# Query and key projections with row-paired scores for a 64-wide attention layer, its norms by pairs and its output by batch

## What was changed

The folded matrices are gone. The weights wq and wk are transposed once (16 transposes in place of 16 matmuls of contraction 64), and queries and keys of a pair of batches are projected in eight chunks of two tiles (two heads to a tile of 128 rows). The scores of a head have contraction 64 and 128 columns; the two heads of a tile lie in rows 0 to 63 and 64 to 127 and write to different banks. The output projection is done batch by batch with tokens on the partitions, into bank 6, without copy and turn. The norms between the layers go by pairs of batches; layer 0's step loop ends two steps earlier for PE, DVE and ACT, and its last pieces stand between layer 1's first ones.

```diff
-        u_even = sb("u_even", [P, H, PAIR])
+        qk_even = sb("qk_even", [P, 2, NT, PAIR])
...
-        u_of = (u_even, km0[:, :, :].rearrange("p i (c k) -> p (i c) k", k=PAIR))
+        qk_of = (qk_even, km0[:, :, :].rearrange("p (a i) (c k) -> p a (i c) k", a=2, k=PAIR))
+        KIND = {"q": 0, "k": 1}
         v1 = v1all
         pT = probs[:, 2:4, :]
-
-        on1 = [resid[:, 2 * t:2 * t + 2, :] for t in range(4)] + \
-              [tok(wmat[:, t * 2 * P:(t + 1) * 2 * P]) for t in range(2)] + \
-              [xn[:, 4 + 2 * t:6 + 2 * t, :] for t in range(2)]
-        z1 = onorm[:, :, :].rearrange("p a q -> p (a q)")
+        on1 = (resid, kT[:, 0, :].rearrange("p (t q) -> p t q", q=P))
         a1 = mat("a1").rearrange("p (h n) -> p h n", n=P)
         kept = mat("a1").rearrange("p (w n) -> p w n", n=HALF)
         L1 = lambda what: sem(f"{what}_L1")
 
-        def pe_a1(e, g):
-
-            for t in range(4):
-                for h in range(2):
-                    r = slice(HD * h, HD * h + HD)
-                    k = 2 * (4 * g + t)
-                    mm = e.matmul(bank(2 * g + h)[:, bt(t)], a1[r, k + 1, :], a1[r, k, :],
-                                  start=True, stop=True)
+        def pe_a1(e, g, to):
+
+            for k in range(4):
+                mm = e.transpose(bank(to)[:, bt(k)], a1[:, 4 * g + k, :], identF[:, :])
             mm.then_inc(sem("a_mm"), 1)
 
-        def act_a1(e, g):
+        def act_a1(e, g, to):
             e.wait_ge(sem("a_mm"), g + 1)
-            e.copy(a1[:, 8 * g:8 * g + 8, :].rearrange("p (t h) n -> p h t n", h=2),
-                   psum[:, 2 * g:2 * g + 2, :].rearrange("p h (t n) -> p h t n", n=P)).then_inc(sem("a_out"), 1)
+            e.copy(a1[:, 4 * g:4 * g + 4, :], tok(bank(to))).then_inc(sem("a_out"), 1)
...
-        def pe_u1(e, i, g):
-            done = i * NT + g
-            if (i, g) == (1, 4):
-                e.wait_ge(sem("xnT_T1"), 2)
+        def chunk_at(i, name, c):
+            return 8 * i + 4 * (c // 2) + 2 * (name == "q") + c % 2
+
+        def chunk_bank(i, name, c):
+            return 7 if i else chunk_at(i, name, c) % 4
+
+        def pe_chunk(e, i, name, c):
+
+            n = chunk_at(i, name, c)
             if i:
-                e.wait_ge(L1("u_out"), done)
-            for h in range(2):
-                mm = e.matmul(bank(7 if i else g % 4)[:, 2 * h * P:2 * (h + 1) * P], a1[:, 2 * g + h, :],
-                              ctxT[:, 2 * i * P:2 * (i + 1) * P], start=True, stop=True)
-            mm.then_inc(L1("u_mm"), 1)
-
-        def act_u1(e, i, g):
-            e.wait_ge(L1("u_mm"), i * NT + g + 1)
-            e.copy(u_of[i % 2][:, 2 * g:2 * g + 2, :], bank(7 if i else g % 4).rearrange("p (h k) -> p h k", h=2))\
-             .then_inc(L1("u_out"), 1)
+                e.wait_ge(L1("c_out"), n)
+            if name == "q" and c == 0:
+                e.wait_ge(sem("xnT_T1"), i + 1)
+            if name == "k" and (i, c) in ((1, 2), (2, 0)):
+                e.wait_ge(sem("xnT_T1"), i + 2)
+            src = xnT if name == "q" else ctxT
+            for t in range(2):
+                mm = e.matmul(bank(chunk_bank(i, name, c))[:, t * PAIR:(t + 1) * PAIR],
+                              a1[:, 2 * (2 * c + t) + KIND[name], :], src[:, i * PAIR:(i + 1) * PAIR],
+                              start=True, stop=True)
+            mm.then_inc(L1("c_mm"), 1)
+
+        def act_chunk(e, i, name, c):
+            e.wait_ge(L1("c_mm"), chunk_at(i, name, c) + 1)
+            e.copy(qk_of[i % 2][:, KIND[name], 2 * c:2 * c + 2, :],
+                   bank(chunk_bank(i, name, c)).rearrange("p (t k) -> p t k", t=2)).then_inc(L1("c_out"), 1)
...
         def chunks(b):
             if b // 2 + 1 >= B // 2:
                 return [(), (), (), ()]
-            return [(4 * (b % 2) + n,) for n in range(4)]
+            c = 2 * (b % 2)
+            return [("k", c), ("k", c + 1), ("q", c), ("q", c + 1)]
 
         def pe_s1(e, b, half):
             i, bb = b // 2, b % 2
-            e.wait_ge(L1("u_out"), i * NT + 4 * half + 4 if b else NT)
+            e.wait_ge(L1("c_out"), chunk_at(i, "q", 2 * half + 1) + 1 if b else 6 + 2 * half)
             if b >= 1:
                 e.wait_ge(L1("exp_done"), 2 * b + half - 1)
-            for g in range(2):
-                h0 = 8 * half + 4 * g
-                mm = e.matmul(bank(2 * half + g), xnT[:, bt(b)], u_of[i % 2][:, h0:h0 + 4, bt(bb)],
-                              start=True, stop=True)
+            qk = qk_of[i % 2]
+            for t in range(4):
+                for pp in range(2):
+                    r = slice(HD * pp, HD * pp + HD)
+                    mm = e.matmul(bank(2 * half + pp)[:, bt(t)], qk[r, 0, 4 * half + t, bt(bb)],
+                                  qk[r, 1, 4 * half + t, bt(bb)], start=True, stop=True)
             mm.then_inc(L1("s_mm"), 1)
...
-            if b >= 2 and b % 2 == 0 and half == 0:
-                e.wait_ge(L1("z_read"), b // 2)
-            for s in range(8):
-                t, pp, h = s // 2, s % 2, 8 * half + s
-                mm = e.matmul(bank(6)[HD * pp:HD * pp + HD, bt(t)],
-                              v1[:, b, h * HD:(h + 1) * HD], pT[:, half, bt(s)],
-                              start=True, stop=True)
+            if half == 0:
+                if b:
+                    e.wait_ge(L1("z_read"), b)
+                else:
+                    e.wait_ge(sem("z_read"), B)
+            for t in range(4):
+                for pp in range(2):
+                    h = 8 * half + 2 * t + pp
+                    mm = e.matmul(bank(6)[HD * pp:HD * pp + HD, bt(t)],
+                                  v1[:, b, h * HD:(h + 1) * HD], pT[:, half, bt(4 * pp + t)],
+                                  start=True, stop=True)
             mm.then_inc(L1("pv_mm"), 1)
 
-        def z1_bank(i):
-            return bank(7 if i == B // 2 - 1 else 6)
-
-        def pe_z1(e, i, tiles=range(NT)):
-            e.wait_ge(L1("o_out"), 4 * (i + 1) - (tiles[-1] < NT - 1))
-            for t in tiles:
-                mm = e.matmul(z1_bank(i)[:, 0:2 * P], mat("o1")[:, bt(t)], on1[t],
+        def pe_z1(e, b):
+            e.wait_ge(L1("o_out"), 2 * b + 2)
+            for t in range(NT):
+                mm = e.matmul(bank(6)[:, 0:P], on1[b % 2][:, t, :], mat("o1")[:, bt(t)],
                               start=(t == 0), stop=(t == NT - 1))
-            if tiles[-1] == NT - 1:
-                mm.then_inc(L1("z_mm"), 1)
-
-        def pe_zturn1(e, i):
-            e.wait_ge(L1("z_out"), i + 1)
-            for bb in range(2):
-                mm = e.transpose(z1_bank(i)[:, bt(2 + bb)], z1[:, bt(bb)], identF[:, :])
-            mm.then_inc(L1("zt_mm"), 1)
+            mm.then_inc(L1("z_mm"), 1)
 
         def pe_l1(e, more):
-            pe_s1(e, 0, 0)
-            pe_s1(e, 0, 1)
             for b in range(B):
                 c = chunks(b)
+                i = b // 2 + 1
                 if b + 1 < B:
                     pe_s1(e, b + 1, 0)
-                if b >= 2 and b % 2 == 0:
-                    pe_z1(e, b // 2 - 1)
-                for g in c[0]:
-                    pe_u1(e, b // 2 + 1, g)
+                if b == 0:
+                    pe_z(e, B - 1)
+                else:
+                    pe_z1(e, b - 1)
+                if c[0]:
...
         def act_out1(e, b, half):
             e.wait_ge(L1("pv_mm"), 2 * b + half + 1)
-            if b >= 2 and b % 2 == 0:
-                e.wait_ge(L1("z_mm"), b // 2)
-            if b == 0 and half:
-                e.wait_ge(sem("turn_T1"), 2)
-            src = bank(6).rearrange("p (t q) -> p t q", q=P)
-            bb = b % 2
-            if half == 0:
-                to = resid[:, :, :].rearrange("p (t c) q -> p t c q", c=2)[:, :, bb, :]
-                e.copy(to, src).then_inc(L1("o_out"), 1)
-            else:
-                to = tok(wmat[:, 0:4 * P]).rearrange("p (t c) q -> p t c q", c=2)[:, :, bb, :]
-                e.copy(to, src[:, 0:2, :])
-                to = xn[:, 4:8, :].rearrange("p (t c) q -> p t c q", c=2)[:, :, bb, :]
-                e.copy(to, src[:, 2:4, :]).then_inc(L1("o_out"), 1)
-
-        def act_z1(e, i):
-            e.wait_ge(L1("z_mm"), i + 1)
-            if i >= 1:
-                e.wait_ge(L1("zt_mm"), i)
-            e.copy(z1, z1_bank(i)[:, 0:2 * P]).then_inc(L1("z_out"), 1)
+            if b >= 2:
+                e.wait_ge(L1("z_mm"), b - 1)
+            e.copy(on1[b % 2][:, 4 * half:4 * half + 4, :], tok(bank(6))).then_inc(L1("o_out"), 1)
...
-        def dve_z1(e, i):
-            e.wait_ge(L1("zt_mm"), i + 1)
-            xs = x[:, 2 * i:2 * i + 2, :]
-            e.tensor_tensor(xs, tok(z1_bank(i)[:, 2 * P:4 * P]), xs, ALU.add).then_inc(L1("z_read"), 1)
-            for b in (2 * i, 2 * i + 1):
-                dve_stats(e, "L1", b, L1("z_read"), i - b)
+        def dve_z1(e, b):
+            e.wait_ge(L1("z_mm"), b + 1)
```

(246 more changed lines are left out.)

21 lines of the change are left out of this document (7 added, 14 removed).

## The computation

```python
# end of layer 0
x = layer_norm(out + resid, ln_gamma, ln_beta)
# layer 1: wq, wk, wv are (128, 16*64), wo is (16*64, 128)
normed = x * rsqrt(mean(square(x)) + 1e-6) * norm_w
q = split_heads(normed @ wq)          # (b, 16, 128, 64)
k = split_heads(ctx @ wk)
v = split_heads(ctx @ wv)
scores = einsum("bhqd,bhkd->bhqk", q, k)
attn = softmax(scores)
out = einsum("bhqk,bhkd->bhqd", attn, v).reshape(b, 128, 1024)
x = x + out @ wo
```

## Where the time went without the edit

| what | value |
| --- | --- |
| median of 3 runs | 406.06 us (405.92 to 407.19) |
| the profiled execution: its time, its span | 407.1 us, 405.3 us |
| PE busy, share of the span | 355.5 us, 88% |
| DVE busy | 224.7 us, 55% |
| ACT busy | 198.0 us, 49% |
| POOL busy | 88.4 us, 22% |
| mean granted clock of PE | 0.987 |

### Its profile

The page is one execution under the profiler, slowest core; times in us unless marked ns, Lnnn a source line. Parts: engine busy times, 40 slices in busy tenths (PEclk is TensorE's granted clock), DMA queues, the critical chain, the costliest instruction groups (busy, mean ns, idle before and its releaser), DMA issues.

```text
span 405.3 us, 8863 instructions
## 1 busy us (share of the span) xinstructions
PE 355.5 (88%) x3517; PEld 214.4 (53%) x3517; DVE 224.7 (55%) x433; ACT 198.0 (49%) x427; POOL 88.4 (22%) x269
## 2 busy tenths in 40 slices
PE   5979989976999999998897999898889899899892
PEld 2434555753667667657453445445555665556551
DVE  6344454547765465757726444354666546546854
ACT  1545545534693775775523333424554453354550
POOL 6042323020100001000016212231333133232321
PEclk9999999996999999999999999999999999999998
DMA  7390000000000000000100100000010000000000
GB/s 236 123 399 3 2 3 2 2 0 0 2 0 1 2 1 2 0 2 14 40 0 2 47 8 28 28 13 15 30 35 21 2 15 2 15 15 4 27 15 26
DMA packets 7450, 11.93 MB, mean 29 GB/s; under 512 B 2025, under 2 KB 4465, under 8 KB 7153
## 3 DMA queue, kind: packets, MB, share of 16 engines
q1 hardware_dynamic: 6720, 10.04, 7.1%
q10 hardware_dynamic: 688, 1.32, 0.9%
HBM read 6.63 MB, written 0.52 MB: 18 GB/s over the span
## 4 chain that ended last, share of the span: by engine, by line
PE 73%; ACT 12%; issue 7%; DVE 4%; DMA 1%; POOL 1%; ACTq 0%; POOLq 0%
PE psum L282 16%; PE psum L338 7%; PE psum L673 7%; PE psum L652 4%; PE psum L317 4%; PE psum L563 4%; PE psum L706 3%; PE psum L291 3%; PE psum L695 3%; ACT probs L757 3%; ACT probs L765 3%; PE psum L684 2%; PE psum L638 2%; PE psum L305 2%; PE psum L351 2%
## 5 line engine op out<-in xcount | busy, mean ns | idle before, releaser
L462 DVE TENSOR_REDUCE maxs<-psum 128x8 f32<-128x1024 f32 x64 | 78.3, 1225 | 93.5 <-PE psum L305 35.7
L388 ACT ACTIVATE probs<-psum 128x1024 f32<-128x1024 f32 x64 | 65.6, 1024 | 108.8 <-PE psum L317 108.8
L282 PE MATMUL psum<-km,qT 32*128 32x512 f32 x256 | 71.0, 634 | 20.6 <-ACT xnT L554 6.5
L291 PE MATMUL psum<-qm,kT 32*128 32x512 f32 x256 | 72.1, 638 | 0.7 <-ACT probs L388 0.7
L282 PEld LDWEIGHTS psum<-km,qT 32*128 32x128 f32 x256 | 20.1, 183 | 35.6 <-issue 20.1
L757 ACT ACTIVATE probs<-psum,maxs 128x128 f32<-128x128 f32 x128 | 34.9, 402 | 4.9 <-DVE maxs L823 4.9
L317 PEld LDWEIGHTS psum<-mrow,sel 32*128 32x128 bf16 x512 | 19.0, 93 | 31.5 <-issue 29.7
L652 PE MATMUL psum<-ctxT,wmat 128*128 128x256 f32 x128 | 34.8, 400 | 0.1
L338 PE MATMUL psum<-probs,vpad 128*32 128x128 f32 x1024 | 34.4, 275 | 0.0
L338 PEld LDWEIGHTS psum<-probs,vpad 128*32 128x32 f32 x1024 | 27.0, 110 | 9.8 <-issue 7.6
L438 POOL CAST mp<-maxs 128x16 bf16<-128x16 f32 x32 | 6.7, 210 | 114.5 <-DVE maxs L462 114.5
(11 more groups left out here) (156 smaller groups left out, 607.7 us busy)
## 6 DMA issues: line engine op xcount, KB each, us to landing
km<-kT SPq DMA_DIRECT2D x30, 64.0 KB, 1.9
wmat<-in_wmat SPq DMA_DIRECT2D x1, 1856.0 KB, 12.8
qm<-qT SPq DMA_DIRECT2D x16, 64.0 KB, 1.9
wmat<-in_wmat SPq DMA_DIRECT2D x1, 1024.0 KB, 7.3
qm<-qT SPq DMA_DIRECT2D x32, 32.0 KB, 1.8
wrow<-in_wrow SPq DMA_DIRECT2D x1, 704.0 KB, 5.2
ctxT<-in_ctxt SPq DMA_DIRECT2D x2, 256.0 KB, 5.3
xnT<-in_xt ACTq DMA_DIRECT2D x2, 256.0 KB, 6.7
```

The lines of the kernel that those rows point to most:

```text
L282: s_mm = e.matmul(bank(j), qT[rg(j), bt(b)], km[L.slot][rg(j), :, bt(b)], start=True, stop=L in (LC, L3), skip_group_check=True)
L291: e.matmul(bank(4 + a), kT[rg(j), M.slot, bt(b)], qm[rg(j), :, bt(b)], start=True, stop=False, skip_group_check=True)
L388: e.activation(probs_of(n, half), bank(4, 2), ACT.Exp, scale=layer(n).scale)\
L462: e.tensor_reduce(maxs[:, n % 2, 8 * half:8 * half + 8], bank(2 * half, 2).rearrange("p (h k) -> p h k", k=P), AX.X, ALU.max, negate=True)\
```

## A guess before measuring

The prediction took PE to bound layer 1: 13 us from the scores less 3 for shared bank 6 leaves 10, plus 6 at the seam between layers, together 16 us: 390 us, with a range of 384 to 398.

## On the chip

Run time went down by 1.5%.

The changed kernel took 400.24 us (median of 4 runs, 399.31 to 402.4) against 406.31 us before: a ratio of 0.9852, with a 95% interval of 0.9823 to 0.9881. It is faster by 6.1 us. Its profiled execution took 399.31 us, with a span of 397.5 us, 7.8 us less than the 405.3 us before. The traces differ by more than the medians because the one after is of the fastest of its four executions and the one before of the slowest.

The account below looks back on a forecast made before the run.

Parts of the forecast that it names:

- PE sets the pace in layer 1's middle: Layer 1: PE is busy 26.82 of a pair's 28.0 us, so shortening its work shortens the kernel until ACT and DVE bound.
- A half's scores take 1.09 us instead of 1.91: Layer 1's scores: eight narrow matmuls in row pairs replace two wide ones, 0.8 us less for each of 16 halves, 13 us.
- The output projection by batch costs about the same: Layer 1's output projection, 3.45 us a pair before, becomes two of eight narrower matmuls, about as long, without copy and turn.
- The bank that the projection shares with the product of probabilities and values costs 3 us in all: Bank 6 in layer 1: PE waits for DVE's read 0.3 to 0.5 us a batch, more in the last two; 3 us off.
- Most of the seam's gap is filled and the clock stays up: Between the layers: idleness and half clock cost 8.8 us; norms by pairs and interleaving layer 0's tail win 6 us.

## Looking back

### Why the prediction was right in kind and wrong in size

The change made the kernel faster, 406.31 to 400.24 us; 390 us had been forecast, with a range of 384 to 398. The main cause of the measured gain is the scores in row pairs: with the pairing alone taken out the changed kernel took 404.31 us, so 4.1 of the 6.1 us hang on it. The main cause of its being 6 us and not 16 is that PE stands twice for a short DVE operation placed late in DVE's program, and works at half clock behind both waits. With both operations moved forward, nothing else touched, the kernel took 392.15 us.

- **PE sets the pace in layer 1's middle.** Right: after the change it is busy for 24.08 of a pair's 25.2 us.
- **A half's scores take 1.09 us instead of 1.91, because matmuls of the same form in the kernel before took that.** Right, to the digit. Run with the two row halves one after the other, a half took 1.64 us. The Trainium skill, TensorEngine Tiling (Array Packing), section Theoretical Speedup, gives "Up to 2×" for a contraction of 64 or less; this case's ratio is 1.64 to 1.09, 1.5.
- **The output projection by batch costs about the same.** Right: 3.96 us a pair, against 3.45 plus 0.44 for the turn.
- **The bank that the projection shares with the product of probabilities and values costs 3 us in all, some tenths in each batch and more in the last two; 10 us remain of the scores' 13.** The place was right and the size too small. PE's waits for that bank were 0.73 us in batch 1, 1.27 in batch 6 and 2.83 in batch 7, and hardly anything between; but PE had waited 0.98 and 1.68 us at the last two places before the change as well, for ACT. What the term left out is the granted clock. Behind the 2.83 us of idleness PE fell to the lower of its two levels, 1.2 GHz, and stayed there for some microseconds. With DVE's residual sum moved ahead of a sum and multiplication in the last two batches the kernel took 395.01 us, 5.2 less, of which only 2.0 are the shorter waits. With the wait kept and PE busied through it by extra matmuls, in the kernel that had the seam's DVE operation moved, the time fell by 3.3 us, from 396.78 to 393.45. So the shared bank cost 5.2 us in the last two batches alone, not 3 in all. The 12 halves of scores from batch 2 on are worth 9.8 us, and the two traces show 5.9 won there.
- **Most of the seam's gap is filled and the clock stays up: 6 of its 8.8 us are won.** This is the step that failed: the seam gave nothing. PE was idle for 6.9 us from 85.0 to 102.2 us where it had been idle for 6.1 from 76.0 to 101.2, and worked 5.6 us at half clock where it had worked 5.5. The 1.9 us that the kernel was ahead when it reached batch 2's scores are less than the 3.3 that the cheaper scores of four halves give. The prediction judged whether there was work to fill the gap and not in which order the other engines would come to it. The next projection chunk needed the bank of layer 0's last output, whose read by DVE, 0.28 us of work, stood behind one maximum and one normalisation: PE waited 5.42 us. With that read moved forward PE went on 3.74 us earlier and the kernel took 396.78; but the half clock stayed, 5.8 us of work at it behind a wait of 1.68. With the wait left as it is and PE busied through it, that stretch ran at full clock and batch 3's scores came 2.5 us earlier than the chunk's own start explains: that is what the half clock of the seam costs. The Trainium skill, TensorE: Matmul & The Clock Gate, section Terms, has a rule for it, the throttled time times one less the ratio; for 5.6 us at half that is 2.8 us as an estimate, and the trace is within 0.3 us of it.

As an estimate the terms add up: 13.1 us of the scores, less 5.2 and 0.7 for the shared bank, less 1.4 (the 1.9 up to batch 2 less the 3.3 of the scores, of which 0.4 were already lost when layer 0's steps began), is 5.8, against 6.1 measured. It mixes medians with two single traces, so the last tenths mean nothing.

DVE had looked harmless, busy for 55% of the span and 59% of a middle pair. What the shares do not show is that PE needs it at one moment: 11.16 of 11.6 us in the seam it is busy, with things that PE is not waiting for.

Why the two moves of 3.5 us (seam) and 5.2 us (end) together gave 8.1 and not 8.7 is within the spread of the runs. Why the half-clock stretch behind the same 2.8 us wait is longer in some executions than in others stays open; no run isolates it. Nor was it tried what the kernel takes with the seam's clock kept up and both reads moved.

### What to carry to other kernels

When PE's work is cut, look in the trace for each bank that PE reuses, for the operation that frees it, and for what stands before that operation in its engine's program; a 0.3 us read behind a normalisation held PE 1.7 and 3.7 us longer than it had to. Put such reads in front. Price a wait of PE with the clock behind it: at the layer's end the clock cost 3.3 us beside 1.7 of waiting too long, in the seam 2.5 beside 3.7. A shorter wait need not give the clock back: in the seam it stayed at half. When a gain is read from the starts of the same work, take off what cheaper work before that point gives, or the gap seems to have given it. And a gain early in the kernel can vanish from the time of a run at a later place with a changing half-clock stretch, so judge a seam by the starts behind it, not by the end alone.

### What was not expected of the hardware

Behind an idle time of PE of 2.83 us in batch 7 the granted clock fell to half (0.89 in the mean of the 16 us around it in one execution, 0.68 in two others with the same wait). In the runs where the longest idle time at this place was 1.10 us the clock stayed at 1.00, and so it did behind 1.68 us in the kernel before and behind 1.9 us in the kernel with the row halves apart. In the seam it fell in a wait of 1.68 us, where PE had been idle for 1.47 us shortly before; so the length of one gap does not tell it. The kernel with the seam's wait filled took as long as without (400.14 against 400.24 us) although its trace had PE 2.8 us earlier at batch 3: in that trace the clock at the end of the layer, 0.68 against 0.89, took back what the clock in the seam had given.
